# An AdaLN block of a state-space mixer and routed experts: scan, gating and GELU in channel order on halves of the array, and a new order of every engine's step

**Trace summary.** The page is one execution under the profiler, slowest core; times in us unless marked ns, Lnnn a source line. Parts: engine busy times, 40 slices in busy tenths (PEclk is TensorE's granted clock), DMA queues, the critical chain, the costliest instruction groups (busy, mean ns, idle before and its releaser), DMA issues. The chain is left out here.

```text
span 802.7 us, 18969 instructions
## 1 busy us (share of the span) xinstructions
PE 684.1 (85%) x4834; PEld 579.1 (72%) x4834; DVE 611.7 (76%) x2191; ACT 564.7 (70%) x1353; POOL 515.7 (64%) x549
## 2 busy tenths in 40 slices
PE   5889999999999989989999998721999999999500
PEld 2777778777778768778778777520999999998400
DVE  3237798898978978979888797542889989988445
ACT  3577887887877868878887886320888888887410
POOL 2233456777757757767777876653477777767654
PEclk9599999999989999999999998555999999999855
DMA  5223232232232222223232234005677777776298
GB/s 186 100 50 89 68 101 68 78 117 78 77 95 83 73 74 97 88 65 105 89 107 66 74 109 98 28 24 141 174 204 199 202 203 203 203 204 187 72 334 293
DMA packets 81198, 98.47 MB, mean 123 GB/s; under 512 B 10305, under 2 KB 60866, under 8 KB 79090
## 3 DMA queue, kind: packets, MB, share of 16 engines
q1 hardware_dynamic: 62258, 72.10, 31.9%
q0 software_dynamic: 8768, 18.24, 6.5%
q10 hardware_dynamic: 10112, 7.49, 2.9%
HBM read 69.93 MB, written 23.66 MB: 117 GB/s over the span
## 5 line engine op out<-in xcount | busy, mean ns | idle before, releaser
L1594 POOL DMA_INDIRECT pair_out<-yb,target x144 | 144.3, 1002 | 60.9 <-issue 45.2
L678 POOL DMA_INDIRECT lists<-ext,pos x128 | 133.5, 1043 | 35.2 <-issue 34.9
L620 POOL TENSOR_TENSOR rstd<-var,neg_half 128x4 f32<-128x4 f32 x47 | 55.1, 1172 | 82.7 <-DVE var L1254 30.0
L88 PE MATMUL bank<-hs_hi,w_up_hi 128*128 128x256 f32 x288 | 88.1, 306 | 0.4
L997 PEld LDWEIGHTS bank<-xc,wts 128*128 128x128 f32 x512 | 66.7, 203 | 22.7 <-issue 20.2
L773 ACT ACTIVATE seg<-csb,cs 128x128 f32<-128x128 f32 x256 | 81.2, 392 | 0.9 <-DMA csb<-cs_rows 0.9
L90 PE MATMUL bank<-hs_hi,w_up_lo 128*128 128x256 f32 x288 | 81.7, 284 | 0.0
L89 PE MATMUL bank<-hs_lo,w_up_hi 128*128 128x256 f32 x288 | 81.6, 283 | 0.0
L88 PE MATMUL bank<-tap_x_hi,h_hi 128*128 128x256 f32 x256 | 80.2, 313 | 0.0
L997 PE MATMUL bank<-xc,wts 128*128 128x64 f32 x512 | 75.5, 294 | 5.4 <-DVE wts L1221 3.7
L1669 PE MATMUL bank<-wo_sb,act_t 128*128 128x128 f32 x576 | 76.8, 276 | 2.4 <-DVE act_t L1713 2.3
(11 more groups left out here) (255 smaller groups left out, 2088.9 us busy)
## 6 DMA issues: line engine op xcount, KB each, us to landing
w1b<-w SPq DMA_DIRECT2D x72, 258.0 KB
csb<-cs_rows SPq DMA_DIRECT2D x16, 1024.0 KB, 4.7
xb<-lists SPq DMA_DIRECT2D x72, 132.0 KB
pair<-pair_out SPq DMA_DIRECT2D x16, 512.0 KB, 5.8
xa<-u SPq DMA_DIRECT2D x16, 256.0 KB
xr<-u SPq DMA_DIRECT2D x16, 256.0 KB
swapped<-bc_t SPq DMA_DIRECT2D x32, 128.0 KB, 2.3
out<-res ACTq DMA_DIRECT2D x16, 256.0 KB, 6.8
```

The costliest lines, as they stand in the source:

```text
L88: pe.matmul(out, left_hi, right_hi, start=start, stop=False)
L620: pool.tensor_tensor(dst[:, :], src[:, :], g.neg_half[:, :], ALU.pow).then_inc(done, 1)
L678: pool.indirect_dma_start(out=g.lists, out_offset=bass.IndirectOffsetOnAxis(ap=pos[q][:, k, c:c + 1], axis=0), in_=ext[:, c, :], in_offset ...
L1594: pool.indirect_dma_start(out=g.pair_out, out_offset=bass.IndirectOffsetOnAxis(ap=target[q][:, s:s + 1], axis=0), in_=yb[q][:, s, :], in_o ...
```

**Starting point.**

- measured times: 796.12, 801.23, 804.80 us; median 801.23 us
- the profiled execution: 804.61 us, span 802.7 us
- busy over the span: TensorE 684.1 us (85%), VectorE 611.7 (76%), ScalarE 564.7 (70%), GpSimd 515.7 (64%)
- from 90 to 500 us (410 us of the mixer): TensorE 395.33, VectorE 350.14, ScalarE 327.70, GpSimd 288.59 us busy; granted clock 0.97
- from 500 to 590 us (end of the mixer, start of the experts): TensorE 53.03, VectorE 50.89, ScalarE 39.20, GpSimd 49.38 us busy; granted clock 0.66
- bias products of one chunk (L946, L947): they start at 308.97 and 309.19 us, the first tap product at 309.40 us
- GpSimd, 200 to 500 us: the adds that end PReLU (L638): 21, mean 1274 ns; scattered writes (L678): 80, mean 1054 ns, with 21.7 us idle before them in which no other engine is waited for
- VectorE, 200 to 500 us: z (L1261): 40, mean 672 ns; carried (L1228): 21, mean 1132 ns; yv, yy and hh (L1243, L1246, L1247): 30 each, mean 419, 425 and 583 ns

**Reference program.**

```python
h = _layernorm(x) * (1 + ca) + sa
# the mixer on h (u below)
z_x_BC_dt = u @ W_in1.T                       # z isn't used
dt = log1p(exp(dt)); A_t = dt * (-exp(A_log))
conv = conv1d(xBC, conv_w, kernel 4, causal, all channels to all) + conv_b
conv = maximum(conv, 0) + prelu_a * minimum(conv, 0)
x, Bmat, Cmat = 256 channels (4 heads of 64), 64, 64
# _ssd with chunks of L // 4 = 128 tokens
A_cumsum = cumsum(A)
Y_diag = einsum('bcln,bcsn,bhcls,bcshp->bclhp', C, B, exp(segsum(A)), X)
states = einsum('bcln,bhcl,bclhp->bchpn', B, exp(A_cumsum[..., -1:] - A_cumsum), X)
Y_off = einsum('bcln,bchpn,bhcl->bclhp', C, states carried over the chunks, exp(A_cumsum))
out = Y_diag + Y_off
h2 = gelu(u @ W_in2.T) * out                  # 256 channels
hn = (h2 - mean) / sqrt(var + 1e-5) * ln_g + ln_b
x = x + ga * (hn @ W_in3.T)
# then: layer norm, top-2 routing over 8 experts, gated experts, x + gb * experts(h)
```

**Modification.**

- Scan: x is held in the array (64 columns for one head) and the weight matrix moves (128 columns), so that the output has channels on the partitions; two heads go to the two column halves of the array. The product with the carried state is accumulated in the same bank: the decay exp(A_cumsum) is multiplied into C beforehand (`decay_c`, from rows that a new pair of DMAs spreads over the partitions), and it runs in quarters of the array, 64 rows by 64 columns. The state lies on 128 partitions, two heads on each half.
- GELU projection in channel order (two groups of three products with 512 moving columns in place of four groups with 256), and gating as two multiplications of 512 columns once the four chunks are done.
- The gated result is turned back by TensorE (eight transposes, as z was before) only for the mean and the variance. Gain, mean and bias of the layer norm are folded into the output weights in setup (`w3_mid`, and a bias row that GpSimd adds to the residual input); 1/sqrt(var) is applied in the residual sum.
- PReLU as the maximum of v and alpha*v, with the signs of the taps flipped in setup if alpha is over 1: one ScalarE and one VectorE instruction in place of three on ScalarE and one on GpSimd.
- The bias of the x channels enters as one product of 512 columns per two chunks in place of two products of 256 columns per chunk.
- The order of the stages in the step of each engine is new.

```diff
+                if j == NJ - 1:
+                    pe.wait_ge(made, 7)
+                    pe.wait_ge(w3_gained, 1)
+                    for i in range(2):
+                        pe.matmul(g.psum[2][:, P:P + D], mean_of[:, :], w3_gain[:, i, :], start=(i == 0), stop=(i == 1))
+                    for i in range(2):
+                        last = pe.matmul(g.psum[3][0:NB, P:P + D], ln_bias[:, i, :], g.w3_sb[:, i, :], start=(i == 0),
+                                         stop=(i == 1))
+                    last.then_inc(w3_summed, 1)
...
+            step(dve.tensor_scalar(rows[:, MB_CB], mod[:, 4 * D:5 * D], 1.0, None, ALU.add))
...
+            step(dve.tensor_tensor(w3_gain[:, :, :], g.w3_sb[:, :, :], bc(g.lngb[:, 0:2], 2, D), ALU.mult))
+            dve.tensor_copy(ln_bias[:, :, :], bc(g.lngb[:, 2:4], 2, NB)).then_inc(w3_gained, 1)
...
+            dve.tensor_tensor(g.w3_mid[:, :, :], w3_gain[:, :, :], bc(g.psum[2][:, P:P + D], 1, 2), ALU.subtract)
+            dve.tensor_tensor(rows[:, MB_AB], g.psum[3][0:NB, P:P + D], rows[:, MB_GA], ALU.mult).then_inc(rows_done, 1)
...
+                    wait(sp, ecs_loaded[q2], n_two_dma)
+                    sp.wait_ge(ecs_made, n2)
+                    sp.dma_start(g.ecs_rows[q2].rearrange("(m l) -> m l", l=P), ecs_t[q2][:, :])\
+                        .then_inc(ecs_stored[q2], 16)
+
+                    wait(sp, c_dec_ready, n0)
+                    sp.wait_ge(ecs_stored[q2], n_dma1)
+                    rows = g.ecs_rows[q2].rearrange("(c j w) -> c j w", c=NC, j=2)
+                    for j in range(2):
+                        sp.dma_start(ecs[q2][j * HALF:(j + 1) * HALF, :, :, :].rearrange("p c h l -> p c (h l)"),
+                                     rows[1:NC, j, :].partition_broadcast(HALF)).then_inc(ecs_loaded[q2], 16)
+
                     wait(sp, y_done, n4b)
                     sp.wait_ge(bc_ready, n2)
-                    sp.dma_start(swapped[q2][0:DS, :], bc_t[q2][DS:2 * DS, :]).then_inc(c_shifted[q2], 16)
-                    sp.dma_start(swapped[q2][DS:2 * DS, :], bc_t[q2][0:DS, :]).then_inc(c_shifted[q2], 16)
+                    sp.dma_start(c_both[q2][0:HALF, :], bc_t[q2][DS:2 * DS, :]).then_inc(c_shifted[q2], 16)
+                    sp.dma_start(b_high[q2][HALF:P, :], bc_t[q2][0:DS, :]).then_inc(c_shifted[q2], 16)
+                    sp.dma_start(c_both[q2][HALF:P, :], bc_t[q2][DS:2 * DS, :]).then_inc(c_shifted[q2], 16)
...
-            def add_prelu(f, r, q, j):
-
-                pool.wait_ge(xc_relu, 2 * f + j + 1)
-
-                wait(pool, y_done, 4 * (f - 1))
-                pool.tensor_tensor(xc[q][:, 2 * j:2 * j + 2, :], x_relu[:, :, :], x_neg[:, :, :], ALU.add)\
-                    .then_inc(xc_ready, 1)
-
...
-                pool.tensor_tensor(w3g[:, :, :], g.w3_sb[:, :, :], bc(mb[q][:, MB_GA], 1, 2), ALU.mult)\
+                pool.tensor_tensor(w3g[:, :, :], g.w3_mid[:, :, :], bc(mb[q][:, MB_GA], 1, 2), ALU.mult)\
                     .then_inc(w3_ready, 1)
+
+            def bias_xr(b, r, q):
+                pool.wait_ge(xr_loaded[q], 16 * r + 16)
+                pool.wait_ge(mb_loaded[q], 16 * r + 16)
+                x = xr[q][:, :].rearrange("p (c d) -> p c d", c=NC)
+                pool.tensor_tensor(x, x, bc(mb[q][:, MB_AB], 1, NC), ALU.add).then_inc(xr_ready, 1)
...
             def step(b, r, q):
                 if has(b, 0):
                     decay_x(b, r, q, (0, 1))
+                    decay_x(b, r, q, (2,))
                 if has(b, -3):
                     scatter(*at(b, r, q, -3), (2, 3))
                 if has(b, -1):
-                    pow_rstd_shift(nmean2, var2, rstd2, shift2, var2_ready, rstd2_made, rstd2_ready, b - 1)
-                if has(b, 0):
-                    add_prelu(b, r, q, 1)
-                    decay_x(b, r, q, (2,))
+                    pow_rstd_shift(nmean2, var2, rstd2, shift2, var2_ready, rstd2_made, rstd2_ready, xn2_ready, b - 1)
+                if has(b, 3):
+                    pow_rstd_shift(nmean1, var1, rstd1, shift1, var1_ready, rstd1_made, rstd1_ready, xn_ready, b + 3)
+                if has(b, 2):
+                    split_h(*at(b, r, q, 2))
                 if has(b, -1):
                     modulate2(*at(b, r, q, -1))
                 if has(b, 0):
                     gate_w3(b, r, q)
+                    bias_xr(b, r, q)
+                    pow_rstd(var, rstd, var_ready, rstd_ready, b)
                 if has(b, -2):
                     scatter(*at(b, r, q, -2), (0, 1))
-                if has(b, 0):
-                    pow_rstd(var, rstd, var_ready, rstd_ready, b)
-                if has(b, 1):
-                    add_prelu(*at(b, r, q, 1), 0)
-                if not has(b, 1) and has(b, 2):
-
-                    split_h(*at(b, r, q, 2))
-                if has(b, 3):
-                    pow_rstd_shift(nmean1, var1, rstd1, shift1, var1_ready, rstd1_made, rstd1_ready, b + 3)
-                if has(b, 1) and has(b, 2):
-                    split_h(*at(b, r, q, 2))
 
...
-                wait(act, hh_ready, 4 * b)
                 wait(act, next_state, 2 * b)
                 act.activation(dec_in[:, :, :].rearrange("p c h -> p (c h)"), dec_arg[:, :], ACT.Exp, scale=-1.0)\
                     .then_inc(dec_ready, 1)
-                act.activation(dec_all[:, :, :].rearrange("p c h -> p (c h)"), csb[q][:, :, P - 1], ACT.Exp, scale=-1.0)\
+                ends_of = csb[q][:, :, P - 1].rearrange("p (c h) -> p c h", c=NC)
+                act.activation(dec_all[0:HALF, :, :], ends_of[0:HALF, :, 0:2], ACT.Exp, scale=-1.0)
+                act.activation(dec_all[HALF:P, :, :], ends_of[HALF:P, :, 2:4], ACT.Exp, scale=-1.0)\
                     .then_inc(dec_ready, 1)
-                act.activation(dec_out[:, :, :].rearrange("p c h -> p (c h)"), cs[q][:, :], ACT.Exp)\
-                    .then_inc(dec_ready, 1)
+
+            def grown(f, r, q):
+                act.wait_ge(cst_ready, f + 1)
+                wait(act, ecs_stored[q], 16 * r)
+                act.activation(ecs_t[q][:, :], cs_t[q][:, :], ACT.Exp, scale=-1.0).then_inc(ecs_made, 1)
...
             def gelu(f, r, q, j):
                 act.wait_ge(u2_done, 2 * f + j + 1)
 
-                wait(act, hh_ready, 4 * (f - 1))
-                act.activation(u2[q][:, 2 * j:2 * j + 2, :].rearrange("p c d -> p (c d)"), ps_u[:, :], ACT.Gelu)\
-                    .then_inc(u2_ready, 1)
-
-            def relu(f, r, q, j):
-
+                wait(act, hh_ready, 2 * (f - 1))
+                act.activation(u2_t[q][:, j, :], ps_u[:, :], ACT.Gelu).then_inc(u2_ready, 1)
+
+            def slope_x(f, r, q, j):
                 act.wait_ge(xc_done, 2 * f + j + 1)
 
                 wait(act, xc_ready, 2 * f + j)
-                x_lin = ps_x[:, :].rearrange("p (c d) -> p c d", c=2)
-                act.activation(x_minus[:, :, :], x_lin, ACT.Relu, scale=-1.0).then_inc(xc_minus, 1)
-                act.activation(x_relu[:, :, :], x_lin, ACT.Relu).then_inc(xc_read, 1)
-                act.wait_ge(xc_minus, 2 * f + j + 1)
-                act.activation(x_neg[:, :, :], x_minus[:, :, :], ACT.Copy, scale=g.neg_alpha[:, 0:1]).then_inc(xc_relu, 1)
-
-            def bias_bc(f, r, q):
-
+                act.activation(x_sloped[:, :, :], ps_x[:, :].rearrange("p (c d) -> p c d", c=2), ACT.Copy,
+                               scale=g.alpha[:, 0:1]).then_inc(xc_slope, 1)
+
+            def slope_bc(f, r, q):
                 act.wait_ge(bc_done, f + 1)
+
                 wait(act, bc_ready, f)
-                act.activation(bc_relu[:, :], ps_bc[:, :], ACT.Relu, bias=g.bcbias[:, 0:1])
-                act.activation(bc_neg[:, :], ps_bc[:, :], ACT.Relu, bias=g.neg_bcbias[:, 0:1], scale=-1.0)\
-                    .then_inc(bc_biased, 1)
+                act.activation(bc_sloped[:, :], ps_bc[:, :], ACT.Identity, bias=g.alpha_bias[:, 0:1],
+                               scale=g.alpha[:, 0:1]).then_inc(bc_slope, 1)
...
-            def norm_affine(b, r, q, j):
-                act.wait_ge(zt_done, 2 * b + j + 1)
-                wait(act, o_done, b)
-                act.activation(hn_t[:, j, :], ps_y[j][:, :], ACT.Identity, bias=g.lngb[:, 2 + j:3 + j],
-                               scale=g.lngb[:, j:j + 1]).then_inc(hn_ready, 1)
 
...
             def step(b, r, q):
                 n, a, f, t = at(b, r, q, 3), at(b, r, q, 2), at(b, r, q, 1), at(b, r, q, -1)
                 if has(b, 0):
+                    lower_arg(b, r, q, 2)
+                    lower_exp(b, r, q, 2)
+                    lower_arg(b, r, q, 3)
                     copy_state(b, r, q)
+                    lower_exp(b, r, q, 3)
                 if has(b, 2):
                     modulate1(*a)
-                if has(b, 0):
-                    lower_arg(b, r, q, 2)
-                    lower_exp(b, r, q, 2)
                 if has(b, 1):
                     copy_cst(*f)
+                    grown(*f)
+                    gelu(*f, 0)
```

(252 more changed lines are left out.)

124 lines of the change are left out of this document (77 added, 47 removed).

**Effect.** Run time went up by 1.9%.

Measured: 817.5 us (815.46 to 821.75) against 802.62 us for the kernel before, a ratio of 1.0186 (95% interval 1.0145 to 1.0227). The change made the kernel slower, by something between 1.5 and 2.3%. The profiled execution took 818.98 us, with a span of 817.1 us.

A forecast was written before the change was run, and what follows sets the result against it. TensorE was taken to bound the mixer; shedding 5.0 us per item, with waits keeping about 2, cut the period from 29.6 to 25.7 us: 3.9 times 15, or 58 us, giving 743 us (717 to 778).

The forecast's parts named there:

- the 5.0 us that TensorE sheds per item: Mixer, TensorE: scan 1.9, state products 1.2, new states 0.8 and bias 1.1 us less, leaving some 23.3 us.
- What TensorE sheds comes off the period: Mixer: TensorE, busy 28.26 of 28.80 us, sets the period until another engine or the chain takes over.
- In-order waits keep about 2 us: Mixer: with TensorE and GpSimd both near 23 us, waits keep about 2 us, for a period of 25.7 us.
- The overlap on the halves of the array: Scan's diagonal part on TensorE: column halves overlap as row halves do, 1.8 us per item, 1.9 less.
- the state part of three chunks: State products on TensorE, as array quarters in groups of four: about 0.7 us in all, 1.2 less.
- The new states: New-state products on TensorE in the mixer: about 0.8 us gained per item, an estimate.
- The busy times of the other engines: Mixer, per item: VectorE near 20 us, ScalarE near 19, GpSimd 20.4 busy, near 22.6 with gaps between scattered writes.
- The end stays within a microsecond or two: Outside the mixer's periods: setup and end change by at most a microsecond or two; experts and join untouched.
- The strongest way to end slower: No column-half overlap, 24 state records run singly, turning back and variance on loop: period 30.4 us, 813 us; slower 0.06.

**Why the prediction was wrong.**

The prediction took TensorE for the bound of the mixer (busy 28.26 of 28.80 us in one step). It let the 5.0 us that TensorE sheds per item come off the period, but for about 2 us kept by waits, from 29.6 down to 25.7 us. It forecast 743 us (717 to 778), and 817.5 us was measured, against 802.62 us before.

**The main cause of the slowdown is the new order of the stages, with the clock that it loses.** Between two residual sums the work of an item now passes through all engines in turn, one waiting for the next, and that round takes 30.6 us in a steady period, though no engine has more than 25 us of work in it. With three stages put in another order and the arithmetic of the changed kernel untouched, the time fell to 780.02 us, a ratio of 0.9692 to the kernel before instead of 1.0186. With the residual sum alone put back to its place in the kernel before, it was 800.21 us, ratio 0.9998: the loss is gone. The round can be read from the timelines of the changed kernel, here each engine's own, put together by time:

```profile
301.38 1.12 DVE L1323 SCALAR_TENSOR_TENSOR x1s<-bank,rstd,xr 128x128 f32 x4
302.64 0.47 PE L90 MATMUL bank<-h_hi,w_hi 128*128 128x512 f32 x1 [1.90 <-DVE x1s L1323]
304.91 0.47 DVE L1290 SCALAR_TENSOR_TENSOR state<-state,dec_all,bank 128x64 f32<-128x64 f32 x2 [2.42 <-PE bank L1050]
307.86 0.16 DVE L1465 TENSOR_SCALAR var<-mv 128x4 f32<-128x4 f32 x1
308.17 1.04 POOL L677 TENSOR_TENSOR rstd<-var,neg_half 128x4 f32<-128x4 f32 x1 [3.35 <-DVE var L1465]
309.84 1.65 ACT L797 ACTIVATE xn<-x1s,shift_tok,rstd 128x128 f32 x4 [2.63 <-POOL shift_tok L684]
311.07 1.01 POOL L677 TENSOR_TENSOR rstd<-var,neg_half 128x4 f32<-128x4 f32 x1 [1.57 <-DVE var L1219]
313.56 1.26 POOL L718 TENSOR_TENSOR xm<-xn,mb 128x512 f32<-128x512 f32 x1
314.99 1.26 POOL L723 TENSOR_TENSOR ext<-xm,mb 128x512 f32<-128x512 f32 x1 [0.17 <-POOL xm L718]
316.31 1.11 PE L1085 MATMUL bank<-ident,ext 128*128 128x128 f32 x4 [2.91 <-POOL ext L723]
319.17 1.42 DVE L1306 BATCH_NORM_STATS2 stat<-bank 128x6 f32<-128x256 f32 x4 [6.23 <-PE bank L1059]
321.22 0.75 DVE L1247 SCALAR_TENSOR_TENSOR bc_t<-bank,bcbias,bc_sloped 128x512 f32<-128x512 f32 x1
326.30 0.37 PE L1012 MATMUL bank<-c_both,bc_t 64*128 64x128 f32 x1 [0.66 <-DMA c_both<-bc_t]
327.06 0.76 DVE L1263 TENSOR_TENSOR gm<-bank,tri 128x256 f32<-128x256 f32 x2 [1.09 <-PE bank L1013]
331.94 1.12 DVE L1323 SCALAR_TENSOR_TENSOR x1s<-bank,rstd,xr 128x128 f32 x4
```

The bracket is how long the engine had stood idle and for whom. The residual sum lets TensorE go on (their bank is shared); TensorE's state lets VectorE go on to the variance of the next norm, GpSimd takes its power, ScalarE norms, GpSimd does another item's power and split first (311.07 to 313.56) and then makes the rows; TensorE waits 2.91 us for them, and the turning back that is ready since 313 us stands behind that wait; VectorE waits 6.23 us for the turning back, and B and C of the next item stand behind that; then come the DMA, the C·B products, the mask, three weight products and the decayed C, and only then the next residual sum, 30.56 us after the first. None of these waits is long enough to look like a bound; the whole round, work and waits together, is the period.

Point by point:

- "What TensorE sheds comes off the period" is the step that failed. It was read from a busy share of 98%, and a full engine was taken for the one that sets the pace. With 1.9 us of TensorE's work per item taken out of the kernel before (eight products of low parts in the convolution of B and C), its time was 802.88 us, ratio 0.9997; 16 x 1.9 = 30 us should have gone. At full clock its period stayed at 28.70 us with 26.34 us of work on TensorE: a chain of waits, there through z, was hidden behind TensorE's work by a few tenths of a microsecond. In other periods the clock took the gain back; from 90 to 470 us it fell from 0.98 to 0.94. A sign was there to be read: three of the fifteen periods of the kernel before took 32.3 to 33.0 us where the others took mostly 28.8, with a clock of 0.90 to 0.95 and TensorE idle for 1.8 to 2.5 us. The prediction averaged them into 29.6 us. The longest of them:

```profile
220.30:253.30 33.00, 31.21 (x203) 25.27 (x201) 26.50 (x97) 24.14 (x57) 21.61 (x23) 0.90 0.25 79
```

- "In-order waits keep about 2 us" was mis-sized. TensorE's work at full clock is 22.95 us per item, as forecast (23.3), and the period is 30.6 us: waits and the clock keep 7.6 us. (The sum itself kept 2.4 us, 25.7 less 23.3.) The prediction listed the new order as a part of the change, and didn't follow one item through it.
- The clock was not in the sum at all. In the changed kernel TensorE stands idle from 313.4 to 316.3 us and gets a low clock right after it. The windows of that stretch, and one behind the next wait for the residual sum (2.49 us, up to 333.21 us), with the columns length, TensorE, weight load, VectorE, ScalarE and GpSimd busy, granted clock, DMA share and GB/s:

```profile
307.60:313.40 5.80, 5.80 (x41) 4.17 (x39) 5.03 (x30) 3.55 (x10) 3.50 (x5) 1.00 0.50 194
313.40:316.30 2.90, 0.00 (x0) 0.00 (x0) 0.00 (x0) 2.14 (x4) 2.73 (x4) 0.94 0.26 66
316.30:319.90 3.60, 3.59 (x20) 3.59 (x20) 0.73 (x3) 2.44 (x6) 1.87 (x2) 0.58 0.00 0
319.90:326.00 6.10, 5.74 (x47) 5.29 (x46) 5.76 (x34) 2.48 (x9) 3.85 (x4) 1.00 0.38 97
...
333.00:337.00 4.00, 3.79 (x25) 2.50 (x26) 0.15 (x2) 3.35 (x6) 1.92 (x2) 0.57 0.39 118
```

  After the idle 2.9 us the granted clock is 0.58 for 3.6 us, close to the lower of the two levels (1.2 of 2.4 GHz), and these 3.6 us lie on the chain. With 16 useless products per item put into the two waits, every steady period had the full clock, and the kernel took 801.73 us, ratio 0.9972, against 1.0186 without them. So some 17 us of the changed kernel's time were the clock's, and with the waits filled no loss is left. The section "HAM oscillation — how this bites in real kernels" of the page "TensorE: Matmul & The Clock Gate" of the Trainium skill tells of a matmul loop in which each burst of matmuls stands behind a wait for a DMA and starts at the low clock, every time. The trace agrees in part: the granted clock was 0.58 behind the wait of 2.91 us and 0.57 behind the one of 2.49 us, but 1.00 behind the one of 1.90 us (302.60 to 306.20 us).
- The overlap on the halves of the array was forecast rightly. A chunk's diagonal part went from 0.91 to 0.49 us (1.8 us per item forecast, 2.0 measured), the state part of three chunks from 1.9 to 1.1 us (0.7 forecast; mis-sized by 0.4 us, since the eight records of a chunk took 0.38 us and not 0.22). The new states went from 0.58 to 0.32 us per chunk, 0.8 us per item, as forecast. The section "Packing small matmuls — row/col tiling" of the page "TensorE: Matmul & The Clock Gate" of the Trainium skill gives a measured speedup of 2.38 times for three column tiles; here the form on two halves takes 0.49 us where the form before takes 0.91, 1.9 times.
- The busy times of the other engines were forecast well: VectorE 20 (19.4 to 19.7 measured), ScalarE 19 (20.5), GpSimd 20.4 (20.0). None of them sets the period.
- "The end stays within a microsecond or two" missed: from the last output projection to the end it is 7.3 us more (290.5 us against 283.2). Of these, 4.2 us come from the scattered writes that now stand ahead of the last item's 1/sqrt(var) on GpSimd: the variance is ready at 534.38 us, and the power starts at 538.57 us.
- The strongest way to end slower named the right period (30.4 us, 813 us) by the order with turning back and variance on the loop, but tied it to column halves that don't overlap, and gave it 6 in 100. They do overlap, and the loop came without that; that its number is close to the measured one is luck in part, since two of its three conditions didn't hold.

Single moves show how the chain is made. With the turning back ahead of the transpose of the normed rows the kernel took 797.09 us (0.9944); with the residual sum ahead of the weight products it took 800.21 us (0.9998). By the ratios they win 2.4% and 1.8% on the changed kernel. In the first the granted clock isn't higher (0.870 against 0.869 over the profiled execution), so that the order won it; in the second, periods of 27.0 us at clock 1.00 stand beside periods of 30.3 us at 0.89, so that the clock may have a good part in it. With three moves (the third makes the normed rows earlier on GpSimd) a steady period takes 27.6 us at clock 0.94, where the changed kernel has 30.6 us at the same clock, with TensorE busy for 24.7 and 24.6 us: these 3.0 us are the order's. How much each move also shifts the stretches of low clock on or off the round isn't settled.

The kernel before wasn't run with its own order and only the new arithmetic. Two of the three moves restore its order; the third goes beyond it, since the new arithmetic makes the variance wait for the turning back, which it didn't before. So how much of the loss the old order would have spared as a whole isn't shown; that the order is the cause rests on the moves and on the two runs that changed TensorE's work.

**What to carry to other kernels.**

An engine that is 98% busy in a software pipeline need not be what sets the period: before a gain is counted on its work, follow one item from an event to the same event of the next item through every engine's order, and compare that sum with the busiest engine. A cheap test is to leave out a little of the busy engine's work: here 30 us of TensorE's work out of the kernel before changed nothing. When stages are put in a new order, look at each blocking wait for what stands behind it on that engine, and look for where the next clock drop comes from.

**What the runs showed of the hardware that was not expected.**

- Less work on TensorE made the changed kernel slower: without 1.9 us of products per item, 827.57 us against 817.5 (ratios 1.03 and 1.0186), with periods at a granted clock of 0.80 and 0.89. More work made it faster: with 3.8 us of useless products per item in TensorE's waits it took 801.73 us, at 1.00.
- In the changed kernel the granted clock was low after waits of TensorE of 2.91 and 2.49 us (0.58 and 0.57 over the next 3.6 and 4 us), and full after one of 1.90 us (1.00 over the next 3.6 us).
- With the residual sum put ahead of the weight products, the same 215 products of an item kept TensorE busy for 22.95 us at a clock of 1.00 and for 26.07 us at 0.89.
- Products in float32 on the two column halves of the array, with different moving data, overlap much as those on row halves do: eight records with 128 moving columns each started over 0.49 us, where eight that fill all columns of the array, with 64 moving columns each, took 0.91 us. The C·B products on the two row halves start 0.01 us apart, and the next pair 0.10 to 0.11 us later.
